# State-space scan: head outputs produced transposed, the gate turned instead of y, four projection stretches a round

**Profiler page.** The page is one execution under the profiler, slowest core; times in us unless marked ns, Lnnn a source line. Parts: engine busy times, 40 slices in busy tenths (PEclk is TensorE's granted clock), DMA queues, the critical chain, the costliest instruction groups (busy, mean ns, idle before and its releaser), DMA issues. The chain is left out here.

```text
span 4420.8 us, 75366 instructions
## 1 busy us (share of the span) xinstructions
PE 3863.7 (87%) x26574; PEld 3348.4 (76%) x26574; DVE 2670.7 (60%) x5892; ACT 1496.7 (34%) x4491; POOL 1028.2 (23%) x1686
## 2 busy tenths in 40 slices
PE   6999999996678999998799999987768599997675
PEld 5888888885546999997499999966545389996454
DVE  6777777775876555555755555583463355555632
ACT  3444444443544222222522222243212244443122
POOL 1111111110011333332033333302027500000175
PEclk9999999997788999999899999988889799998898
DMA  1000000000010100001100000000349600002497
GB/s 61 9 10 9 10 9 10 10 2 29 29 41 20 34 33 33 33 33 28 49 20 30 33 33 33 33 29 10 117 114 257 169 1 1 1 1 78 122 250 179
DMA packets 148588, 221.89 MB, mean 50 GB/s; under 512 B 26025, under 2 KB 102505, under 8 KB 147578
## 3 DMA queue, kind: packets, MB, share of 16 engines
q1 hardware_dynamic: 123194, 174.72, 12.5%
q0 software_dynamic: 25152, 44.06, 4.9%
HBM read 182.22 MB, written 36.50 MB: 49 GB/s over the span
## 5 line engine op out<-in xcount | busy, mean ns | idle before, releaser
L1594 PE MATMUL ssm_pBC<-ssm_x_inner_high,ssm_w_bc_high 128*128 128x256 f32 x2304 | 701.2, 304 | 8.7 <-DVE ssm_w_bc_low L1759 8.7
L1594 PE MATMUL ssm_pBC<-ssm_x_inner_low,ssm_w_bc_high 128*128 128x256 f32 x2304 | 643.0, 279 | 0.0
L1594 PE MATMUL ssm_pBC<-ssm_x_inner_high,ssm_w_bc_low 128*128 128x256 f32 x2304 | 641.6, 278 | 0.0
L1594 PEld LDWEIGHTS ssm_pBC<-ssm_x_inner_high,ssm_w_bc_high 128*128 128x128 f32 x2304 | 436.5, 189 | 11.5 <-issue 8.9
L1594 PEld LDWEIGHTS ssm_pBC<-ssm_x_inner_low,ssm_w_bc_high 128*128 128x128 f32 x2304 | 437.4, 190 | 2.4
L1594 PEld LDWEIGHTS ssm_pBC<-ssm_x_inner_high,ssm_w_bc_low 128*128 128x128 f32 x2304 | 435.8, 189 | 0.0
L2396 POOL DMA_INDIRECT x_rows<-moe_exp_out,moe_token_of_slot x128 | 203.1, 1587 | 74.3 <-issue 35.2
L874 POOL TENSOR_TENSOR attn_a_oss_eps<-attn_a_oss,attn_a_eps_o 128x4 f32<-128x4 f32 x64 | 13.4, 209 | 877.0 <-ACT attn_a_on L779 877.0
L2387 POOL DMA_INDIRECT moe_exp_xe<-xn_rows,moe_token_of_slot x128 | 133.4, 1042 | 266.4 <-issue 148.4
L313 POOL TENSOR_TENSOR ssm_carrier<-all_ones 128x1 f32<-128x1 f32 x96 | 43.0, 448 | 637.1 <-PE ssm_pG L1617 637.1
L1742 ACT ACTIVATE ssm_BC<-ssm_pBC,ssm_bc_bias_now 128x256 f32<-128x256 f32 x96 | 45.5, 474 | 422.3 <-PE ssm_pBC L1594 422.3
(11 more groups left out here) (522 smaller groups left out, 12197.4 us busy)
## 6 DMA issues: line engine op xcount, KB each, us to landing
moe_w<-in_w13T SPq DMA_DIRECT2D x128, 352.0 KB, 4.1
ssm_w_bc<-in_xw_bc SPq DMA_DIRECT2D x78, 512.0 KB, 5.5
moe_w<-in_w2T SPq DMA_DIRECT2D x128, 192.0 KB, 4.9
attn_a_w_stage<-in_w_qkvg SPq DMA_DIRECT2D x56, 128.0 KB, 2.1
xn_rows<-moe_first_xn SPq DMA_DIRECT2D x2, 2560.0 KB
x_rows<-moe_route_zero_rows SPq DMA_DIRECT2D x2, 2176.0 KB, 8.7
x_rows<-all_x SPq DMA_DIRECT2D x2, 2048.0 KB, 8.6
all_x<-x_rows SPq DMA_DIRECT2D x8, 512.0 KB, 4.9
```

The lines of the kernel that those rows point to most:

```text
L1594: last = mm(pBC[q][:, h, :], ws[w_part][:, k, h, :], xm[x_part][:, k, ds((m % HB) * SEQ, SEQ)], start=(k + h + w_part + x_part == 0), stop ...
```

**Timings so far.**

| | before |
|---|---|
| time, median of 3 (lowest to highest) | 4426.31 us (4423.5 to 4431.34) |
| profiled execution: time, span | 4422.55 us, 4420.8 us |
| TensorE busy over the span | 3863.7 us, 87% |
| VectorE, ScalarE, GpSimd busy | 60%, 34%, 23% |
| projection matmuls (line 1594) | 3 x 2304, from 1380.7 to 2869.5 us |

**Reference program.**

```python
xp = (x @ x_proj_w.T + x_proj_b).reshape(Bsz, L, H, 1 + 2 * S)      # x: convolved, silu
Bs = Bs / jnp.maximum(jnp.linalg.norm(Bs, axis=-1, keepdims=True), 1e-12)
Cs = Cs / jnp.maximum(jnp.linalg.norm(Cs, axis=-1, keepdims=True), 1e-12)
...
diff = (1.0 - a_t)[..., None] * u_red
boost = jax.nn.relu(jnp.tanh(beta[None, :] * ns))
alpha = jnp.clip(alpha_base[None, :] + (1.0 - alpha_base[None, :]) * boost, 0.01, 0.999)
h = alpha[..., None, None] * h + (1.0 - alpha)[..., None, None] * u_t
y = jnp.einsum('bhs,bhsd->bhd', C_t, h)
...
Y = Y * jax.nn.silu(z)
out = Y @ out_proj_w.T + out_proj_b
return hidden_states + res_gate * out
```

**Modification.**

- The outputs of the two heads are made transposed: x is stationary (64 columns), `ad` moves (256 and 128 columns), and head u's result goes to partitions u*64 to u*64+63 of `pY`. Both heads stand together behind the last chunk.
- y is no longer turned. The gate `gz` is multiplied by C's inverse norm on VectorE, turned on TensorE into the other half of `pY`, and copied by ScalarE to `gnT`; VectorE's product of `pY` and `gnT` is `yzT`, which the output projection reads.
- Stretches: chunks 0-2, 3-5, 6-8, 9-11 (before: 0-1, 2, 3-5, 6-9, 10, 11).
- Weight groups of 5, 5 and 2 chunks (before 4, 4, 4).
- GpSimd copies `ab_now` ahead of the powers, not behind them.
- In the convolution block, a chunk's head sums come four chunks behind its projection, not three.

```diff
-KG = 3
-GS = CM // KG
+BOUNDS = (0, 5, 10, CM)
+KG = len(BOUNDS) - 1
...
-            for c in range(CM + 3):
+            for c in range(CM + 4):
                 if c < CM:
                     project(c)
-                if c >= 3:
-                    head_sums(c - 3)
+                if c >= 4:
+                    head_sums(c - 4)
...
                 if back:
 
+                    wait(pool, wj_ready, n)
+                    G.tensor_copy(ab_now[:], ab[:, :, ds((n // HB) * 2, 2)]).then_inc(ab_copied, 1)
                     pool.wait_ge(ss_kept, n + 1)
...
                     G.tensor_tensor(inv[:, 1].rearrange("p t u -> p (t u)"), q8[:, 1].rearrange("p t u -> p (t u)"), small8[:, 0:4], ALU.pow).then_inc(invc_ready, 1)
-                    wait(pool, wj_ready, n)
-                    G.tensor_copy(ab_now[:], ab[:, :, ds((n // HB) * 2, 2)]).then_inc(ab_copied, 1)
...
-                def outputs(u):
-                    pe.wait_ge(ad_ready[u], n + 1)
-                    if u == 0:
-                        wait(pe, x_added, n)
-                    d = slice(u * DM, (u + 1) * DM)
-                    y0, y1 = pY[:, u * DM:(u + 1) * DM], pY[:, P + u * DM:P + (u + 1) * DM]
-                    mm(y0, ad[u][:, 0, :], xt[p][:, 0, d], start=True, stop=True)
-                    mm(y1, ad[u][:, 1, :], xt[p][:, 0, d], start=True, stop=False)
-                    last = mm(y1, ad[u][:, 2, :], xt[p][:, 1, d], start=False, stop=True)
-                    if u == 1:
-                        last.then_inc(y_out, 1)
-
-                def turn_y():
+                def turn_gate():
+                    pe.wait_ge(gn_ready, n + 1)
+                    wait(pe, x_added, n)
+                    for t in range(TPB):
+                        last = tr(pY[:, SEQ + t * P:SEQ + (t + 1) * P], gz[p][:, t, :], g.ident[:])
+                    last.then_inc(gnT_out, 1)
+
+                def outputs():
+                    for u in range(2):
+                        pe.wait_ge(ad_ready[u], n + 1)
+                    pe.wait_ge(gnT_kept, n + 1)
+                    for u in range(2):
+                        d = slice(u * DM, (u + 1) * DM)
+                        mm(pY[d, 0:SEQ], xt[p][:, 0, d], ad[u][:, 0:2, :], start=True, stop=False, skip_group_check=True)
+                    for u in range(2):
+                        d = slice(u * DM, (u + 1) * DM)
+                        last = mm(pY[d, P:SEQ], xt[p][:, 1, d], ad[u][:, 2, :], start=False, stop=True, skip_group_check=True)
+                    last.then_inc(y_out, 1)
+
+                def project_out():
                     pe.wait_ge(yz_ready, n)
-                    for t in range(TPB):
-                        last = tr(pY[:, t * P:(t + 1) * P], yz[:, t, :], g.ident[:])
-                    last.then_inc(yzT_out, 1)
-
-                def project_out():
-                    pe.wait_ge(yzT_kept, n)
...
-                part(range(0, 2))
-                if tail:
-                    turn_y()
-                part(range(2, 3))
+                part(range(0, 3))
                 if back:
                     squares()
                     products(0)
...
-                part(range(6, 10))
+                part(range(6, 9))
                 if back:
-                    outputs(0)
-                part(range(10, 11))
+                    turn_gate()
+                part(range(9, 12))
                 if back:
-                    outputs(1)
-                part(range(11, 12))
+                    outputs()
                 if front:
                     turn_x()
...
-                if tail:
-                    act.wait_ge(yzT_out, n)
-                    F(yzT[:], pY[:, 0:SEQ], ACT.Copy).then_inc(yzT_kept, 1)
...
+                if back:
+                    act.wait_ge(gnT_out, n + 1)
+                    wait(act, yz_ready, n)
+                    F(gnT[:], pY[:, SEQ:2 * SEQ], ACT.Copy).then_inc(gnT_kept, 1)
                 if split:
                     split_high(m // HB + 1, 1, wx_used[1], m + 1)
...
+                    dve.wait_ge(invc_ready, n + 1)
+                    dve.wait_ge(gz_ready, n + 1)
+                    V.tensor_tensor(gz[p][:].rearrange("p t (u d) -> p (t u) d", u=2), gz[p][:].rearrange("p t (u d) -> p (t u) d", u=2),
+                                    inv[:, 1].rearrange("p t u -> p (t u)").unsqueeze(2).to_broadcast([P, 4, DM]),
+                                    ALU.mult).then_inc(gn_ready, 1)
+                if back:
                     for u in range(2):
...
                 if back:
                     dve.wait_ge(y_out, n + 1)
-                    dve.wait_ge(invc_ready, n + 1)
-                    wait(dve, yzT_out, n)
-                    yv = yz[:].rearrange("p t (u d) -> p (t u) d", u=2)
-                    st.done(V.tensor_tensor(yv, pY[:, 0:SEQ].rearrange("p (t d) -> p t d", d=DM),
-                                            inv[:, 1].rearrange("p t u -> p (t u)").unsqueeze(2).to_broadcast([P, 4, DM]), ALU.mult))
-                    V.tensor_tensor(yz[:], yz[:], gz[p][:], ALU.mult).then_inc(yz_ready, 1)
+                    wait(dve, o_out, n)
+                    V.tensor_tensor(yzT[:], pY[:, 0:SEQ], gnT[:], ALU.mult).then_inc(yz_ready, 1)
```

More of the change, by code:

```diff
@@ L1238, in load_group @@
     def load_group(self, sp, c, k):
-        sp.dma_start(self.wx[:, k * GS:(k + 1) * GS],
-                     self.a["xw_bc"][ds(c % CM, 1), :, k * GS:(k + 1) * GS, :].rearrange("a p k (b n) -> p (a k) b n", b=2)
+        at = slice(BOUNDS[k], BOUNDS[k + 1])
+        sp.dma_start(self.wx[:, at],
+                     self.a["xw_bc"][ds(c % CM, 1), :, at, :].rearrange("a p k (b n) -> p (a k) b n", b=2)
                      ).then_inc(self.wx_loaded[k], 16)
@@ L1473, in scan_block @@
     ad = [s.sb(f"ad{u}", [P, 3, P]) for u in two]
-    yz, yzT = s.sb("yz", [P, TPB, P]), s.sb("yzT", [P, SEQ])
+    gnT, yzT = s.sb("gnT", [P, SEQ]), s.sb("yzT", [P, SEQ])
     pBC = [s.ps(f"pBC{p}", [P, 2, SEQ]) for p in two]
@@ L1482, in scan_block @@
     (pool_ready, x_copied, xm_copied, bc_out, bc_kept, bc_squared, z_out, z_kept, z_tanh, gz_ready,
-     xt_out, xt_kept, ss_out, ss_kept, inv_ready, g_ready, invc_ready, gt_ready, alpha_ready, al_out, y_out, yz_ready, yzT_out,
-     yzT_kept, o_out, x_added, wj_ready) = (s.sem(n) for n in (
+     xt_out, xt_kept, ss_out, ss_kept, inv_ready, g_ready, invc_ready, gt_ready, alpha_ready, al_out, y_out, yz_ready, gn_ready,
+     gnT_out, gnT_kept, o_out, x_added, wj_ready) = (s.sem(n) for n in (
          "pool_ready", "x_copied", "xm_copied", "bc_out", "bc_kept", "bc_squared", "z_out",
          "z_kept", "z_tanh", "gz_ready", "xt_out", "xt_kept", "ss_out", "ss_kept", "inv_ready", "g_ready", "invc_ready", "gt_ready",
-         "alpha_ready", "al_out", "y_out", "yz_ready", "yzT_out", "yzT_kept", "o_out", "x_added", "wj_ready"))
+         "alpha_ready", "al_out", "y_out", "yz_ready", "gn_ready", "gnT_out", "gnT_kept", "o_out", "x_added", "wj_ready"))
     a_out, decay_ready, ad_ready = ([s.sem(f"{n}{u}") for u in two] for n in ("a_out", "decay_ready", "ad_ready"))
@@ L1509, in group @@
     def group(tile, k):
-        return tile[:, k * GS:(k + 1) * GS]
+        return tile[:, BOUNDS[k]:BOUNDS[k + 1]]
     with nc.Block() as block:
@@ L1589, in project_bc @@
                         wait(pe, bc_squared, m - 1)
-                    if k % GS == 0:
-                        pe.wait_ge(w_low[k // GS], m // HB + 1)
+                    if k in BOUNDS:
+                        pe.wait_ge(w_low[BOUNDS.index(k)], m // HB + 1)
                     for h in range(2):
@@ L1597, in project_bc @@
                         last.then_inc(bc_out, 1)
-                    elif k % GS == GS - 1:
-                        last.then_inc(wx_used[k // GS], 1)
+                    elif k + 1 in BOUNDS:
+                        last.then_inc(wx_used[BOUNDS.index(k + 1) - 1], 1)
                 def project_z():
@@ L1831, in round_ @@
                     dve.wait_ge(z_tanh, m + 1)
+                    wait(dve, gnT_out, m - 1)
                     V.scalar_tensor_tensor(out=gz[q][:], in0=zth[:], scalar=1.0, in1=zt[:], op0=ALU.add,
@@ L1837, in round_ @@
                     dve.wait_ge(y_out, n + 1)
-                    dve.wait_ge(invc_ready, n + 1)
-                    wait(dve, yzT_out, n)
-                    yv = yz[:].rearrange("p t (u d) -> p (t u) d", u=2)
-                    st.done(V.tensor_tensor(yv, pY[:, 0:SEQ].rearrange("p (t d) -> p t d", d=DM),
-                                            inv[:, 1].rearrange("p t u -> p (t u)").unsqueeze(2).to_broadcast([P, 4, DM]), ALU.mult))
-                    V.tensor_tensor(yz[:], yz[:], gz[p][:], ALU.mult).then_inc(yz_ready, 1)
+                    wait(dve, o_out, n)
+                    V.tensor_tensor(yzT[:], pY[:, 0:SEQ], gnT[:], ALU.mult).then_inc(yz_ready, 1)
                 if split:
                     split_low(m // HB + 1, 1)
-            run(dve, round_, 1 + 2 + 4 + 1, st)
```

(1 more changed line is left out.)

**Forecast.** TensorE was taken to bound the scan; 48 us from outputs, 13 from alpha waits and 7 from convolution made 68 us, less a few for new waits, giving 4364 us, range 4338 to 4402 us.

**Effect.** The edit saved 1.7% of the run time.

| | before | after |
|---|---|---|
| time, median of four runs each | 4427.47 us (4423.5 to 4431.34) | 4352.67 us (4348.07 to 4357.52) |
| ratio, 95% interval | | 0.9831 (0.9814 to 0.9848) |
| span of the profiled execution | 4420.8 us | 4350.7 us |
| VectorE, GpSimd busy share | 60%, 23% | 60%, 24% |
| first convolution block, first matmul to first projection | 101.4 us | 94.5 us |

The kernel is 1.7% faster.

A forecast was written before the change was run, and what follows sets the result against it.

The forecast's parts named there:

- What limits the scan: In the scan, TensorE bounds: busy 98.9 of 100 us at full clock, so time comes only from its instructions and few waits.
- The main cause: Heads' outputs in the scan: eight instructions overlapping in separate column halves cost 0.85 us a round, against 1.35 before.
- The size of that term: Heads' outputs in the scan: 0.5 us a round over 96 rounds, 48 us gained.
- The range's upper end of 4402 us: Heads' outputs with no overlap of columns: in series 1.28 us a round, hardly a gain; time 4402 us.
- The waits for alpha, 13 us: TensorE's 16.7 us alpha wait nearly vanishes through the early base copy and halved last weight group: 13 us gained.
- new waits: Waits the change might add: a few us taken off the 68 us sum.
- The convolution, 7 us: Convolution sums one chunk later stop holding up projections; VectorE's wait there is 11.8 us in one half: 7 us in both.
- The way to slower: Gate product delays VectorE's scans 0.43 us; masks 1 us late each round would lose 96 us: 4454 us; slower 0.04.
- The sum: Whole kernel: terms sum to 68 us, less a few for new waits; 4364 us predicted.

**Why the prediction was right, and where its parts were off.**

**What limits the scan.** The step: TensorE is busy 98.9% of the scan at full granted clock, so only its own instructions and waits count. That held: afterwards VectorE is busy for 54% of the scan blocks, and TensorE for 98.2 and 99.6% of the two blocks (before 97.5 and 98.9%), with a round of 13.66 us in place of 14.11.

**The main cause: the two heads' products run side by side.** The step: in series the eight new instructions cost 1.28 us, against 1.35 for the twelve old; side by side, as the scores show it in halves of the array's rows, 0.85. Measured: 0.80 us for all eight, while one head's four alone took 0.79. With the products kept apart (the first head's written 128 columns wide, the second's behind it) outputs and x's turn (the transpose of x for the next round) grew from 1.00 to 1.74 us, the scan blocks by 53.9 us to what they were before the change, and the kernel took 4405.5 us, 0.997 of the kernel before in place of 0.983. So without the overlap almost nothing of the scan's 55.1 us would be left, even with fewer stretches and an earlier alpha. The Trainium skill, "TensorE: Matmul & The Clock Gate", section "Why this matters for your kernels", says that matmuls whose outputs start at different column groups run concurrently; the traces here agree, for two halves of 64 columns and fp32 operands.

**The size of that term.** I had 48 us. Round against round it is 43: 0.32 us for outputs and x's turn, and 0.12 us because six stretches of projections became four. I had charged the changeovers (0.09 us each) to the old outputs but not to the new ones. What one costs is shown by x's turn moved into a stretch of its own: rounds without a weight split took 0.14 us more (13.79 against 13.65), rounds with one no more than before, and the scans together 8.1 us, 0.084 a round. The series cost was too small as well: 1.28 us by the sum, 1.54 in the run that kept the products apart. The range's upper end of 4402 us, meant as the case without overlap, rested on it; that case took 4405.5 us, in a sitting where the kernel before was 8 us shorter than here.

**The waits for alpha, 13 us.** The wait did fall from 16.7 to 2.6 us, but my reasons for it were partly wrong, and it was not all gain: a round behind a weight split took 0.70 us more than the others before the change and still 0.44 more after it, since TensorE now waits there for split weights. I gave the fall to the early copy of alpha's base and to the smaller last weight group. Putting the copy back late cost the scans 7.2 us, and 7.5 with groups of 4, 4, 4. The smaller last group brought nothing: groups of 4, 4, 4 made the scans 5.9 us shorter, since the first group of 5 chunks is split later and holds up the next projection. With copy and groups both put back, the wait was 5.4 us, not 16; the rest left with the outputs' new place, which lets VectorE finish splitting weights 0.56 us earlier, as far as the traces tell; no run moved the outputs alone. The sum had 13 us for alpha less 6 for new waits, 7 in all; waits and the scans' ends together gave about 12. That the two are so near is luck: the errors cancel.

**The convolution, 7 us.** The step: head sums that come one chunk later no longer hold up the projections, so VectorE waits less. The mechanism held, and the term was about half of what it should be. It measured 13.1 us: 6.9 and 6.2 in the two blocks. With the sums three chunks behind again, 14.4 us came back and VectorE's wait for the first convolution product rose from 6.0 and 5.9 us, in one place of each block, to 12.8 and 12.5 in five. I had rightly left out half of the wait as a start-up cost, but then took only 7 of the remaining 11.8 us, without a row for it.

**The way to slower.** The step: the gate product pushes VectorE's scans back 0.43 us and the masks (`ad`) might come 1 us late for the outputs. They did not: the second head's mask ends at 1420.36 in the timeline, the outputs start at 1420.89, and TensorE waits for a mask only in the last round of each half. The margin is 0.53 us, where I had 0.35. In VectorE's timeline, the kernel after:

```profile
1420.02 0.34 DVE L1833 SCALAR_TENSOR_TENSOR ssm_ad<-ssm_pA,ssm_wj,ssm_decay 128x128 f32<-128x128 f32 x1
```

**The sum.** 43 us from the round, about 12 from waits and the scans' ends, 13 from the convolution and 2 from untouched code make the 70 us between the profiled spans; the medians are 74.8 us apart, and the prediction, 4364 us, was 11 us too high. The 6 us that it took off for new waits match the 5.9 us that the grouping of 5, 5, 2 cost, but no row stood behind them. By the scans' lengths the change is a little better without that grouping; the timed ratios, 0.9822 without and 0.9831 with it, overlap.

**What to carry to other kernels.**

Where TensorE limits and two small products are independent, give them outputs in different halves of the partitions, so that both use 64 columns of the array, and issue them next to each other: here both took the time of one. Count changeovers between kinds of matmul as well, at 0.09 to 0.14 us each on this path. And where an in-order engine waits for a late result with work for another engine queued behind it, put the waiting work one step later; here that shortened each convolution block by 6 to 7 us and freed the block's limiting engine.

**What the runs showed of the hardware.**

**VectorE and GpSimd on small operands.** A sum of 128x4 elements on VectorE took 0.61 us before and 0.16 us after. The tile view of alpha, before and then after (minimum, median and maximum in ns):

```profile
L1802 DVE TENSOR_TENSOR ssm_alpha_raw<-ssm_alpha_raw,ssm_alpha_base_now x96: 161/606/609, 1399.5 to 2876.5; 128x4 f32<-128x4 f32 x96
```

```profile
L1801 DVE TENSOR_TENSOR ssm_alpha_raw<-ssm_alpha_raw,ssm_alpha_base_now x96: 161/161/165, 1387.7 to 2804.4; 128x4 f32<-128x4 f32 x96
```

Before, it ran beside a copy on GpSimd, in the timeline of both engines:

```profile
1413.47 0.60 DVE L1802 TENSOR_TENSOR ssm_alpha_raw<-ssm_alpha_raw,ssm_alpha_base_now 128x4 f32<-128x4 f32 x1
...
1413.45 0.61 POOL L1544 COPY ssm_xc<-all_xT 128x512 f32<-128x512 f32 x1
```

The copy starts 0.02 us ahead and both end at 1414.06 to 1414.07. With the base copied late in the changed kernel the median is again 605 ns, with the early copy 161: in 94 of 96 rounds of the kernel before the sum starts some 0.02 us behind that copy and ends 0.01 to 0.02 us behind it. The Trainium skill, "SBUF — State Buffer", section "Who interferes with whom", says that a VectorE instruction with two inputs in SBUF contends with a GpSimd instruction that reads SBUF, that the lock is exclusive and that issue order decides who blocks; these rows agree. Not every GpSimd instruction did it: in the kernel after, the sum starts 0.6 us into a power on GpSimd whose inputs are in SBUF, and is not held (timelines of VectorE and of GpSimd):

```profile
1414.22 0.16 DVE L1801 TENSOR_TENSOR ssm_alpha_raw<-ssm_alpha_raw,ssm_alpha_base_now 128x4 f32<-128x4 f32 x1
...
1413.62 1.01 POOL L1569 TENSOR_TENSOR ssm_inv<-ssm_ssq_bounded,ssm_minus_half 128x4 f32<-128x4 f32 x1
```

Why that one does not block, no run here shows.

**The granted clock after a short wait.** In the convolution block before, TensorE stood idle for 2.4 us ahead of every second chunk's sums, and the six sums behind it ran at the lower of the two clock levels (1.2 GHz), 0.43 us apart; after, the waits ahead of the fourth to eighth chunk's sums are 1.1 to 1.25 us and those sums run at 2.4 GHz, 0.23 us apart. (The first chunk's sums, and most of those at the block's end, where no projections are left between them, run at the lower level in both kernels.) Windows over such sums, before and then after (length, busy times, clock):

```profile
1345.40:1347.90 2.50, 2.50 (x6) 1.31 (x7) 2.46 (x3) 1.43 (x2) 0.00 (x0) 0.50 0.00 0
```

```profile
1341.70:1343.00 1.30, 1.30 (x6) 0.57 (x6) 1.30 (x2) 0.27 (x1) 0.00 (x0) 1.00 0.00 0
```

So holding TensorE up cost twice: the wait, and the slower sums behind it. What share each has in the 13 us that the two convolution blocks gained was not separated.
